# A routed attention block on eight cores: another order of calls on every engine, waits reordered, and unread bf16 products on TensorE

**Trace summary.** The page is one execution under the profiler, slowest core; times in us unless marked ns, Lnnn a source line. Parts: engine busy times, 40 slices in busy tenths (PEclk is TensorE's granted clock), DMA queues, the critical chain, the costliest instruction groups (busy, mean ns, idle before and its releaser), DMA issues.

```text
span 300.9 us, 7077 instructions; the slowest of 8 cores (300.0 to 300.9 us)
## 1 busy us (share of the span) xinstructions
PE 267.2 (89%) x2048; PEld 171.3 (57%) x2048; DVE 270.7 (90%) x680; ACT 265.4 (88%) x802; POOL 256.1 (85%) x297
## 2 busy tenths in 40 slices
PE   0294389988999999999999999999999999999874
PEld 0173136646556565566865665677556667665453
DVE  6679998999999999999499999996999999999972
ACT  2369879999999999999999999999898978999981
POOL 4102599999998999899999999999999999999950
PEclk9999559999999999999999999999999999999998
DMA  6740325373363325403074352433632633210000
GB/s 148 164 102 9 71 54 114 74 168 89 79 138 75 73 47 130 113 4 80 10 167 109 73 122 59 102 84 87 147 72 56 136 81 71 65 47 2 20 1 17
DMA packets 14410, 24.53 MB, mean 82 GB/s; under 512 B 3892, under 2 KB 7860, under 8 KB 14372
## 3 DMA queue, kind: packets, MB, share of 16 engines
q1 hardware_dynamic: 14036, 24.03, 35.0%
q0 software_dynamic: 192, 0.02, 0.1%
q10 hardware_dynamic: 144, 0.03, 0.0%
HBM read 2.58 MB, written 0.52 MB: 10 GB/s over the span
## 4 chain that ended last, share of the span: by engine, by line
DVE 29%; POOL 24%; PE 22%; issue 13%; ACT 7%; SPq 3%; DMA 1%; POOLq 0%; DVEq 0%; ACTq 0%
POOL rot L268 8%; POOL prod_k L258 7%; POOL scaled L2367 6%; DVE merged L1673 5%; DVE neg_max L1681 4%; PE p_sum L603 4%; DVE prod_q L1661 4%; PE p_alt L603 4%; PE p_misc L646 3%; DVE probs L1711 2%; PE p_qk L571 2%; SPq L322 2%; PE p_pt L624 2%; PE p_pt L635 2%; DVE probs L1710 1%
## 5 line engine op out<-in xcount | busy, mean ns | idle before, releaser
L258 POOL TENSOR_TENSOR prod_k<-kept_k,pair_cs 128x1024 f32<-128x1024 f32 x30 | 71.0, 2367 | 0.5 <-POOL rot L268 0.5
L2367 POOL TENSOR_SCALAR scaled<-exp,recip,wslot 128x128 f32<-128x128 f32 (+1 forms) x128 | 62.8, 504 | 8.2 <-DVE recip L1689 7.5
L1681 DVE TENSOR_REDUCE neg_max<-merged 128x4 f32<-128x1024 f32 x64 | 59.7, 946 | 0.7
L603 PE MATMUL p_sum<-rot 64*128 64x512 f32 (+1 forms) x256 | 54.9, 527 | 2.9 <-DVE rot L268 1.4
L603 PE MATMUL p_alt<-rot 64*128 64x512 f32 (+1 forms) x256 | 54.1, 520 | 0.4 <-DVE merged L1673 0.3
L268 POOL TENSOR_TENSOR rot<-prod_q 128x512 f32<-128x512 f32 x32 | 41.9, 1309 | 3.8 <-DVE prod_q L1661 3.8
L1661 DVE TENSOR_TENSOR prod_q<-p_qk,pair_cs 128x1024 f32<-128x1024 f32 x32 | 38.9, 1215 | 1.4 <-issue 1.1
L268 POOL TENSOR_TENSOR rot<-prod_k 128x512 f32<-128x512 f32 x31 | 39.6, 1277 | 0.6
L1673 DVE TENSOR_TENSOR merged<-p_sum,later 128x512 f32<-128x512 f32 x48 | 32.7, 682 | 4.8 <-ACT later L1101 4.7
L624 PE MATMUL p_pt<-ident,probs 128*128 128x128 f32 x192 | 33.4, 283 | 3.7 <-DVE yT L1653 1.9
L1127 ACT ACTIVATE probsT<-p_pt 128x384 f32<-128x384 f32 x64 | 31.7, 495 | 4.7 <-PE p_pt L624 4.5
(11 more groups left out here) (196 smaller groups left out, 593.7 us busy)
## 6 DMA issues: line engine op xcount, KB each, us to landing
pair_cs<-cs SPq DMA_DIRECT2D x124, 128.0 KB, 2.4
kept_k<-both_k SPq DMA_DIRECT2D x32, 128.0 KB, 2.3
pair_code<-code SPq DMA_DIRECT2D x64, 8.0 KB
wq_sb<-in_L_attn_wq_dram SPq DMA_DIRECT2D x1, 512.0 KB, 6.4
wo_sb<-in_L_attn_wo_dram SPq DMA_DIRECT2D x1, 512.0 KB, 6.6
out_dram<-x_res SPq DMA_DIRECT2D x4, 128.0 KB, 2.0
x_res<-in_L_attn_x_dram SPq DMA_DIRECT2D x1, 384.0 KB, 7.1
freqs_bf<-shape_constants SPq DMA_DIRECT2D x1, 240.0 KB, 5.8
```

Of the source, the lines that this page charges most:

```text
L258: tt(prod_k[:, :, :].rearrange("p c (s i) -> p c s i", s=2), kept_k[:, kv % 2].rearrange("p c (o i) -> p c o i", o=1).broadcast_to([128, 2 ...
L603: mm(spots(h, n), rot[rows(h), r, 0, q:q + 128], keys(rot[rows(h), r, 1]), start=(n == 0), stop=False)
L1681: nc.vector.tensor_reduce(neg_max[:, m, to], merged[:, m, cols].rearrange("p (a j) -> p a j", a=4), AX.X, ALU.max, negate=True).then_inc(m ...
L2367: ts(scaled[:, r, cols], exp0[:, r, cols], recip0[:, r, n:n + 1], wslot[:, b, n, g, 0:1], ALU.mult, ALU.mult).then_inc(scaled_made, 1)
```

**Starting point.**

| | before |
|---|---|
| time, median of 3 runs | 302.78 us (302.62 to 302.97) |
| span of the profiled execution, slowest core | 300.9 us |
| spans of all cores | 300.0 to 300.9 us |
| TensorE matmul busy | 267.2 us (89%) |
| VectorE busy | 270.7 us (90%) |
| ScalarE busy | 265.4 us (88%) |
| GpSimd busy | 256.1 us (85%) |
| mean granted TensorE clock, slowest core | 0.968 |

**Computes.**

```python
xn = layernorm(x)                                   # x: 32 x 256 x 128
q, k, v = xn @ wq, xn @ wk, xn @ wv                 # 16 heads, 4 key/value heads, D = 64
logits = (xn @ wr)                                  # 16 heads x 4 nodes
tk_vals, tk_idx = top_k(logits, 2); tk_w = softmax(tk_vals)
member = one_hot(tk_idx, 4).sum(-2) > 0
pos = cumsum(member, tokens) - member               # position of a token within its node
for n in range(4):
    c, s = cos_c[pos[n]], sin_c[pos[n]]
    qr, kr = q * c + rotate_half(q) * s, k * c + rotate_half(k) * s
    scores = where(causal & member[n] of the key, qr @ kr.T / 8, -1e9)
    outs[n] = softmax(scores) @ v
y = (tk_w * outs[tk_idx]).sum() @ wo
s = xn @ Win + bin_                                 # 64 columns
g = (relu(s[..., None] * W1 + b1) * W2).sum(-1) + b2  # 16 inner units each
out = x + y + g @ Wout + bout
```

**Change tried.** The lists of all five engines are put in another order, mostly by moving calls one to three places; the work is the same. In the fill the moves are larger. On VectorE the stages 8, 14, 17, 15, 9 and 10 of `route(1, ..)` and the fractions of the second sequence come later against the first pairs of heads. On TensorE `bias`, `transpose_positions(1)` and the turns of the second sequence come behind the first scores, and 29 products of bf16 ones, 512 columns wide, that nobody reads stand in four places (`warm` was defined before, but not called). GpSimd takes the first rotated queries before the first slices of the inner layer. SyncE places the codes of three pairs before it copies the second key. ScalarE loads the table of the square root and that of the sine at other places. In four helpers the waits are reordered or one of two is left out, and GpSimd waits once on its own semaphore.

```diff
@@ block.sync
             place_blocks()
-            spread_k(0, 0)
             place(0, 0, 0)
             place(0, 1, 0)
             place(0, 2, 0)
-            place(0, 3, 0)
+            spread_k(0, 0)
             replicate(0, 1, 0)
@@ block.tensor, helpers
-                pe.wait_ge(k_kept, 2 * b + kv // 2 + 1)
-                wait(pe, q_prod, H if hp % 4 else 0)
+                if hp % 4:
+                    pe.wait_ge(q_prod, H)
+                else:
+                    pe.wait_ge(k_kept, 2 * b + kv // 2 + 1)
...
                 if part == 0:
+                    pe.wait_ge(rot_made, 2 * H + 2)
                     landed, value = placed(b, hp, code_in)
                     pe.wait_ge(landed, value)
-                    pe.wait_ge(rot_made, 2 * H + 2)
...
-                pe.wait_ge(ones_made, 1)
                 for _ in range(count):
-                    mm(score_banks[3][:, 0:128], ones_bf[:, :], ones_bf[:, :], start=True, stop=True)
+                    mm(score_banks[3].rearrange("p (o n) -> p o n", o=4), ones_bf[:, :],
+                       ones_bf[:, :].rearrange("p (o n) -> p o n", o=1).broadcast_to([128, 4, 128]), start=True, stop=True)
@@ block.tensor, list
             logits(0)
+            project_k(0, 0)
             positions(0)
-            project_k(0, 0)
             transpose_x(1)
             transpose_x(2)
-            project_q(0, 0, 0)
             gate(0)
...
             turn_pair()
+            warm(7)
             turn(0, 3, p_exp)
             positions(1)
+            project_q(0, 0, 0)
+            warm(13)
+            project_q(0, 1, 0)
+            warm(1)
             codes(1, 1)
-            bias()
-            transpose_positions(1)
-            turn(1, 0)
-            project_q(0, 1, 0)
+            warm(8)
             scores(0, 0, 0)
             scores(0, 0, 1)
             scores(0, 0, 2)
-            turn(1, 1)
             project_q(0, 2, 0)
+            bias()
+            transpose_positions(1)
             scores(0, 1, 0)
             scores(0, 1, 1)
+            turn(1, 0)
             project_q(0, 3, 0)
-            turn(1, 2)
...
@@ block.scalar
-                act.wait_ge(max_made, 2 * H + 2)
                 if s == 0:
+                    act.wait_ge(max_made, 2 * H + 2)
                     wait(act, scaled_made, 2 * (G - 1))
                     wait(act, coef1_step, 2 * (G - RING) + 1)
                     to = exp0[:, g % 2]
                 else:
                     wait(act, probs_made, G)
+                    act.wait_ge(max_made, 2 * H + 2)
...
             keep_whole(0, 0, score_banks[0], first_wholes[0])
-            load_sine()
+            keep_whole(0, 1, score_banks[1], first_wholes[1])
+            keep_whole(0, 2, score_banks[2], first_wholes[2])
+            keep_values(0, 0)
             keep_pair()
-            absolutes(0, 0, 0)
-            keep_values(0, 0)
-            keep_whole(0, 1, score_banks[1], first_wholes[1])
             relu(0, 0, 1)
             relu(0, 0, 2)
+            trig_pair()
...
@@ block.vector
                 H = b * HP + hp
+                dve.wait_ge(q_mm, H + 1)
                 dve.wait_ge(*pair_tables(b, hp))
-                dve.wait_ge(q_mm, H + 1)
...
             fraction_pair()
             route(1, 6)
+            fractions(0, 0, 0, score_banks[0], first_wholes[0])
             route(1, 7)
+            fractions(0, 0, 1, score_banks[1], first_wholes[1])
+            fractions(0, 0, 2, score_banks[2], first_wholes[2])
             route(1, 16)
+            multiply_q(0, 0)
+            fractions(0, 0, 3, p_exp, first_wholes[3])
+            multiply_k(dve, tt, 0, 0)
             route(1, 8)
-            fractions(0, 0, 1, score_banks[1], first_wholes[1])
+            add_rotated(dve, tt, 0, 0, 1)
             route(1, 14)
-            fractions(0, 0, 2, score_banks[2], first_wholes[2])
             route(1, 17)
+            multiply_q(0, 1)
+            merge(0, 0, 0)
+            multiply_k(dve, tt, 0, 1)
             route(1, 15)
-            fractions(0, 0, 3, p_exp, first_wholes[3])
-            multiply_q(0, 0)
+            merge(0, 0, 1)
+            merge(0, 0, 2)
...
@@ block.gpsimd
                 last.then_inc(ffn_step, 1)
+                pool.wait_ge(ffn_step, 1)
...
             split_gate_weights()
+            add_rotated(pool, tt, 0, 0, 0)
             weigh(0, 0)
             weigh(0, 1)
             weigh(0, 2)
+            weigh(0, 3)
             gather(0, 1)
-            weigh(0, 3)
             gather(0, 2)
             gather(0, 3)
-            add_rotated(pool, tt, 0, 0, 0)
+            add_rotated(pool, tt, 0, 1, 0)
```

More of the change, by code:

```diff
@@ L364, in _ @@
             replicate(0, 4, 0)
+            place(0, 3, 0)
+            spread_k(0, 2)
             place(0, 4, 0)
+            spread_k(0, 3)
             place(0, 5, 0)
-            spread_k(0, 2)
             replicate(0, 5, 0)
-            spread_k(0, 3)
             replicate(0, 6, 0)
+            place(0, 6, 0)
             replicate(0, 7, 0)
             replicate(1, 0, 1)
-            place(0, 6, 0)
+            place(0, 7, 0)
+            place(1, 0, 1)
+            replicate(1, 1, 1)
@@ L754, in _ @@
             transpose_probs(0, 7, 3)
+            project_q(1, 1, 1)
+            mix_values(0, 3, 0, 8)
+            codes(2, 0)
             scores(0, 6, 1)
-            transpose_positions(2)
-            mix_values(0, 3, 0, 8)
             scores(0, 6, 2)
             transpose_probs(0, 8, 4)
-            turn(2, 0)
+            scores(0, 7, 0)
+            transpose_probs(0, 9, 4)
             project_q(1, 2, 1)
-            transpose_probs(0, 9, 4)
-            scores(0, 7, 0)
             mix_values(0, 4, 0, 10)
@@ L773, in _ @@
             mix_values(0, 5, 0, 12)
-            project_k(1, 1)
-            turn(2, 2)
-            transpose_probs(0, 12, 6)
             scores(1, 0, 2)
             scores(1, 1, 0)
+            transpose_probs(0, 12, 6)
+            project_k(1, 1)
             transpose_probs(0, 13, 6)
-            project_q(1, 4, 1)
+            scores(1, 1, 1)
+            turn(2, 1)
             mix_values(0, 6, 0, 14)
-            scores(1, 1, 1)
-            transpose_probs(0, 14, 7)
             scores(1, 1, 2)
@@ L785, in _ @@
             scores(1, 2, 0)
+            transpose_probs(0, 14, 7)
+            scores(1, 2, 1)
             transpose_probs(0, 15, 7)
-            project_q(1, 5, 1)
[L788 to L792, removed]
-            project_q(1, 6, 1)
[L794 to L798, removed]
+            project_q(1, 4, 1)
@@ L799, in _ @@
+            turn(2, 2)
+            mix_values(0, 7, 0, 16)
+            scores(1, 2, 2)
+            scores(1, 3, 0)
+            transpose_probs(1, 0, 0)
+            turn(2, 3)
+            project_q(1, 5, 1)
+            transpose_probs(1, 1, 0)
+            scores(1, 3, 1)
+            mix_values(1, 0, 1, 2)
+            scores(1, 3, 2)
+            scores(1, 4, 0)
+            transpose_probs(1, 2, 1)
+            project_q(1, 6, 1)
             gate(1)
             transpose_probs(1, 3, 1)
-            scores(1, 3, 2)
@@ L802, in _ @@
-            scores(1, 4, 0)
+            scores(1, 4, 1)
             mix_values(1, 1, 1, 4)
-            scores(1, 4, 1)
+            values(2, 0)
+            transpose_probs(1, 4, 2)
             scores(1, 4, 2)
-            transpose_probs(1, 4, 2)
-            values(2, 0)
+            scores(1, 5, 0)
             transpose_probs(1, 5, 2)
-            scores(1, 5, 0)
+            project_q(1, 7, 1)
+            project_out(0, 0, 0, True)
+            mix_values(1, 2, 1, 6)
             scores(1, 5, 1)
-            mix_values(1, 2, 1, 6)
@@ L812, in _ @@
-            project_out(0, 0, 0, True)
-            project_q(1, 7, 1)
+            scores(1, 5, 2)
+            transpose_probs(1, 6, 3)
+            project_k(2, 0)
             project_out(0, 0, 1, True)
             project_out(0, 0, 2, True)
-            project_k(2, 0)
-            transpose_probs(1, 6, 3)
-            scores(1, 5, 2)
+            transpose_probs(1, 7, 3)
             project_q(2, 0, 0)
-            transpose_probs(1, 7, 3)
             scores(1, 6, 0)
@@ L823, in _ @@
             mix_values(1, 3, 1, 8)
+            codes(3, 1)
+            scores(1, 6, 2)
+            transpose_probs(1, 8, 4)
             project_q(2, 1, 0)
-            transpose_probs(1, 8, 4)
-            scores(1, 6, 2)
-            codes(3, 1)
             transpose_probs(1, 9, 4)
@@ L909, in _ @@
             transpose_probs(2, 12, 6)
+            project_k(3, 1)
+            transpose_probs(2, 13, 6)
             scores(3, 1, 0)
-            transpose_probs(2, 13, 6)
-            project_q(3, 4, 1)
[L913 to L917, removed]
+            scores(3, 1, 1)
+            mix_values(2, 6, 0, 14)
+            scores(3, 1, 2)
+            scores(3, 2, 0)
+            transpose_probs(2, 14, 7)
+            project_q(3, 4, 1)
             transpose_probs(2, 15, 7)
```

(245 more changed lines are left out.)

926 lines of the change are left out of this document (433 added, 493 removed).

**Forecast.** Behind the fill, TensorE, GpSimd and ScalarE, nearly full together, were taken as the bound. Scores 2.1 us earlier plus 1 us from faster scores gave 3.1, less 0.1 lost: net 3.0, so 299.8 us, range 296.6 to 303.0.

**Effect.** Run time went up by 0.88%.

| | before | after |
|---|---|---|
| time, median | 302.97 us | 305.42 us |
| ratio after to before | | 1.0088 (95%: 1.006 to 1.0116) |
| span of the profiled execution, slowest core | 300.9 us | 303.6 us (core 2) |
| spans of the eight cores, lowest to highest | 300.0 to 300.9 us | 298.9 to 303.6 us |
| TensorE, VectorE, ScalarE, GpSimd busy | 267.2, 270.7, 265.4, 256.1 us | 274.0, 270.1, 266.0, 255.7 us |

What follows compares the result with a forecast made beforehand.

Steps and rivals of the forecast that it cites:

- the price of the postponed work: TensorE, VectorE and GpSimd work moved behind the first scores or rotation: GpSimd's slack absorbs its debt; 0.1 us lost.
- The query product on VectorE comes 2.8 us earlier: Fill, VectorE: routing stages go behind the product, two fractions of 0.67 us stay ahead; 4.15 less 1.34 is 2.8 us.
- 0.7 was forecast: Between query product and first scores: stage 8 (0.65 us) returns ahead of the rotated key; scores start about 2.1 us earlier.
- the slack in the stretch of 75 to 150 us: GpSimd, busy 71.85 of 75 us, has 3.15 us of slack, so the debt can be absorbed.
- The first scores also run faster: End of fill, TensorE: if unread products lift the clock, four products take 1.08 us, not 2.08; chain sees half of 2 us.
- the way to the other side: GpSimd's postponed slices (about 5 us) and new full-stretch orders cost more than the fill brings: 304 us; chance of slower 0.23.
- The full stretch passes an earlier start on: 75 to 150 us: three engines nearly full, little to win by reordering; the gain must come from starting it earlier, net 3.0 us.

**Why the prediction was wrong.**

The forecast was 299.8 us (296.6 to 303.0), faster; measured 305.42, slower by 0.9%. Main cause: in the profiled execution TensorE stayed at its low level, 1.2 GHz, until 28 to 31 us on five of eight cores, and the chain that leads to the first rotated query and the first scores runs through TensorE there (logits, positions, turns). Twelve logit products of the second routing group took 2.66 us instead of 1.45, and on the slowest core the turns 1.04 instead of 0.61 and the values 2.04 instead of 1.10. These cores ended at 300.7 to 303.6 us, the three others at 298.9 to 299.7, and the slowest core is the time. With seven more unread products put into TensorE's wait at 14.5 us, the logit products took 1.45 us on all eight cores and the kernel 301.85 us, 3.6 us less than the change and 0.4% less than the kernel before. That is still 2 us above the forecast: a second term, the price of the postponed work, was about 3 us too low.

- **The query product on VectorE comes 2.8 us earlier, since fewer routing stages stand ahead of it; all that leads up to these stages was taken as unchanged, without a reason.** This is the step that failed. VectorE's order was read rightly. But the product's sines wait for the fraction of the first pair, and that for the logits, positions and turns on TensorE. The change took the query projection out of these (TensorE busy 7.04 us of 15 to 22.5 on the slowest core of the kernel before, 4.07 on that of the change), and the full speed, which the cores of the kernel before reached at about 19 to 21 us, came at 21 to 31. On the slowest core three shifts cancel. The fraction came at 30.37 us instead of 27.36, 3.0 later. From it to the product it took 4.27 us instead of 8.18, 3.9 less where 2.8 was forecast: GpSimd stood still, and three of VectorE's routing operations took 0.55 us each, which with GpSimd's slices beside them had taken 0.93, 0.96 and 0.96 in the kernel before. From the product to the first scores it took 5.70 us instead of 4.81, 0.9 more where 0.7 was forecast. So the first scores came at 40.34 us instead of an expected 38.2; the three cores with the early speed had them at 37.8 to 38.5. With the projection alone put back the logit products took 1.4 to 2.0 us on every core, but it delayed six cores by about 1 us, and the kernel took 304.56.
- **The postponed work can be absorbed; 0.1 us is lost.** Wrong as well, and as large. From the first scores to the fourth combined head it took 25.2 to 26.1 us before and 28.3 to 29.0 after, whichever speed a core had shown, and 28.5 to 29.2 with the speed repaired. So the repaired kernel, with its first scores 3.8 us ahead of the kernel before (median of the cores), was 1.0 ahead at the fourth combined head. VectorE, which now does the routing there, has no idle time from 45 to 60 us, and three of its postponed routing operations (the copy of the positions, the weights of the slots and a subtraction) take 3.74 us together where in their old places they took 0.97. Timeline of VectorE, slowest core after:

```profile
44.94 1.42 DVE L1640 TENSOR_TENSOR pos_bf<-sel 128x192 bf16<-128x192 f32 x1
...
50.33 1.38 DVE L1629 TENSOR_TENSOR wslot<-sv,ssum 128x64 f32<-128x64 f32 x1
...
53.37 0.94 DVE L1622 TENSOR_TENSOR sv<-sv,smax 128x192 f32<-128x192 f32 x1
```

  and slowest core before:

```profile
34.67 0.36 DVE L1633 TENSOR_TENSOR pos_bf<-sel 128x192 bf16<-128x192 f32 x1
...
36.67 0.22 DVE L1622 TENSOR_TENSOR wslot<-sv,ssum 128x64 f32<-128x64 f32 x1
...
40.51 0.39 DVE L1615 TENSOR_TENSOR sv<-sv,smax 128x192 f32<-128x192 f32 x1
```

  In the new places each of the three starts while GpSimd works on 128x512 or 128x1024 elements and ends 0.1 to 0.2 us behind it (GpSimd's ends: 46.15, 51.63 and 54.10 us). With GpSimd's first three slices put back into its 24 us wait, the first two took 0.76 and 0.82 us instead of 1.42 and 1.38, and the stretch 1.1 us less; but the slices then slowed VectorE ahead of the first scores by 1.1 to 1.5 us, and the kernel took 305.62. GpSimd also takes weighted slices ahead of the second pair's key, and the scores of that pair waited 1.9 us for it. No run moved the three operations back alone, so how the 3 us divide stays open. I had read the slack in the stretch of 75 to 150 us, and the debt fell due at 40 to 70.
- **The first scores also run faster, and the chain sees half of 2 us.** Not refuted: four score products took 1.13 us instead of 2.08. With 29 unread products put into the kernel before, three cores had that speed and needed 11.0 to 11.2 us from the query product to the third merge, the five others, at 1.48 to 1.70 us, 12.2 to 12.5; against the same cores of the kernel before the three had gained 0.8 to 1.5 us. That kernel took 305.05 us against 303.0 all the same: seven of the unread products stood in front of the first scores, which began 1.4 us later (median), and VectorE waited twice for a late copy of the tables. What unread products are worth hangs on where they stand: in a wait at 14.5 us, ahead of the work of TensorE that the fraction waits for, seven were worth 3.6 us.
- **As the way to the other side: GpSimd's postponed slices, or new orders that cost in the full stretch, and 304 us.** That the time came near was in part luck. The slices are about 1 us of the 3; the low level of TensorE between 15 and 31 us, which is 3.6 of the 5.6 us between forecast and time, was not named; and the orders in the full stretch fall away: a kernel with the old fill and the new order behind it was 5.6 us late at the tenth combined head, where the two orders meet, and lost nothing more in the 200 us after.
- **The full stretch passes an earlier start on.** Right in the main: the repaired kernel was 1.5 us ahead of the kernel before at the second combined head and 1.9 at the last (median of the cores). A lag can also grow: core 5's lead of 2.5 us over core 2 at the first scores was 4.7 at the end, and among the five late cores the spans differ by 2.9 us at starts within 0.9. What adds to it on single cores stays open; a spread of 2.7 us was left with the speed repaired.

The clock column of the stretches does not show any of this: it says 1.00 for 22.5 to 30 us on the core where the products take nearly twice as long, as long as in stretches of the kernel before at 0.50 (four products 1.06 us in both, 0.63 at the full level). The Trainium skill, "TensorE: Matmul & The Clock Gate", section "What's actually happening", says that "the default state is throttled, and activity releases the throttle"; the durations here agree, 2.66 us against 1.45. Its section "Seeing it yourself" warns that the trace's events of the gate can be unreliable and wants them cross-checked, which this case bears out.

**What to carry to other kernels.**

Before moving work out of an engine's idle-looking fill, ask what its being busy did for the rest: here one projection less at 18 us left TensorE slow for up to 10 us longer on a chain that waits for it, and seven unread products in the wait before it cured that. Check the speed by the duration of a product that recurs, not by the clock column, and on every core: the slowest core of eight is the time, so what hits a core only sometimes hits the kernel nearly always. And price postponed work against the stretch in which it falls due, not against the average slack of the long middle, and with the duration that it has beside the other engines there: three small operations of VectorE took 3.74 us beside a full GpSimd, and 0.97 before.

**What the runs showed of the hardware.**

- Whether the speed rose early differed between cores that run the same program within one execution: 1.45 us and 2.66 us for the same twelve products, beginning within 1 us of each other.
- VectorE and GpSimd lengthen each other's operations. VectorE's selections of 128x384 took 0.55 us while GpSimd stood still and 1.05 and 1.08 with GpSimd's slices beside them; its product of 128x64 took 1.38 us beside GpSimd's product of 128x1024 and 0.22 in its old place. GpSimd's sum of 128x512 takes 1.28 us at 36.02 and 2.25 us at 43.90, where VectorE's key product and position copy run over the whole of it. Timeline of GpSimd, slowest core after:

```profile
36.02 1.28 POOL L268 TENSOR_TENSOR rot<-prod_q 128x512 f32<-128x512 f32 x1 [23.98 <-DVE prod_q L1668]
...
43.90 2.25 POOL L268 TENSOR_TENSOR rot<-prod_q 128x512 f32<-128x512 f32 x1
...
47.37 1.26 POOL L268 TENSOR_TENSOR rot<-prod_k 128x512 f32<-128x512 f32 x1
```
